# End of a two-layer kernel: gathers two a state, gathered rows weighed on ScalarE, the last batch's rows added on TensorE, the gate in halves of the sequence

## The diff under test

GpSimd issues two gathers in each of states 5 to 11. ScalarE multiplies every gathered row by its gate, in place: quarters 0 and 1 ahead of the last state's decays, 2 and 3 after them. VectorE adds the weighed rows of batch 0 to `X` with four operations of 128x512 in place of 16 of 128x128. The weighed rows of batch 1 are added by TensorE through the identity into the two output banks, one quarter of them ahead of the last products, one behind; `scan_out(1)` adds onto them. Eight matmuls whose result is overwritten follow the first of these. VectorE's last gate is cut by halves of the sequence, and each quarter of `scan_out(1)` waits for its own half.

```diff
@@ gpsimd
                 add(n, 0)
                 add(n, 1)
                 if n > LATE // 2 - 2:
-                    gathers(1)
+                    gathers(2)
             gathers(len(rows))
@@ scalar
+            def weigh_rows(q):
+                act.wait_ge(s_g1[q], 16 * 8)
+                for k in range(2):
+                    for t in range(4):
+                        row = G1b[q // 2][:, 8 * (q % 2) + 4 * k + t, :]
+                        r = nc.scalar.activation(row, row, ACT.Copy, scale=wsel[1 + q // 2][:, k, 4 * (q % 2) + t:4 * (q % 2) + t + 1])
+                r.then_inc(s_gw, 1)
+
-            with act.Fori(LATE, STATE) as n:
+            with act.Fori(LATE, STATE - 1) as n:
                 decay(n, 0)
                 decay(n, 1)
+            weigh_rows(0)
+            weigh_rows(1)
+            decay(STATE - 1, 0)
+            decay(STATE - 1, 1)
+            weigh_rows(2)
+            weigh_rows(3)
@@ tensor
             def scan_out(b):
-                pe.wait_ge(s_yt, 2 * b + 2)
                 if b == 0:
+                    pe.wait_ge(s_yt, 2)
                     pe.wait_ge(s_dr, 8)
                     pe.wait_ge(s_rkr, 3)
                 for q in range(2):
+                    if b:
+                        pe.wait_ge(s_yt, 4 + 2 * q)
                     for t in range(4):
                         tt = 4 * q + t
                         for k in range(2):
                             r = mm(PS[:, OUT_BANK[b] + q, t * P:(t + 1) * P], SRb[b][:, k, tt * P:(tt + 1) * P], w_out[:, k, :],
-                                   start=(k == 0), stop=(k == 1))
+                                   start=(k == 0 and not b), stop=(k == 1), skip_group_check=b > 0)
                     r.then_inc(s_op, 1)
...
+            def add_rows(q):
+                pe.wait_ge(s_gw, q + 1)
+                for k in range(2):
+                    at = 8 * (q % 2) + 4 * k
+                    mm(bank(OUT_BANK[1] + q % 2), ident, GA[:, at:at + 4, :].rearrange("p t d -> p (t d)"),
+                       start=(k == 0), stop=(k == 1), skip_group_check=True)
+
+            def keep_busy(at, number):
+                for _ in range(number):
+                    mm(bank(at), R3[:, 0:P], R3[:, 0:BANK], start=True, stop=True)
+
+            pe.wait_ge(s_sn, 2 * STATE - 1)
+            add_rows(2)
+            keep_busy(OUT_BANK[1] + 1, 8)
             add_y(STATE - 1, 0)
             add_y(STATE - 1, 1)
+            add_rows(3)
             scan_out(1)
@@ vector
-            def combine_second(b):
-                for q in (2 * b, 2 * b + 1):
-                    dve.wait_ge(s_g1[q], 16 * 8)
+            def combine_second():
+                for q in range(2):
+                    dve.wait_ge(s_gw, q + 1)
+                    x = X[:, 4 * q:4 * q + 4, :]
                     for k in range(2):
                         if k:
-                            dve.wait_ge(s_gu, NT + 8 * q + 4)
-                        for t in range(4):
-                            x = X[:, 4 * q + t, :]
-                            stt(x, G1b[q // 2][:, 8 * (q % 2) + 4 * k + t, :], wsel[1 + b][:, k, 4 * (q % 2) + t:4 * (q % 2) + t + 1], x,
-                                ALU.mult, ALU.add).then_inc(s_gu, 1)
+                            dve.wait_ge(s_gu, NT + 2 * q + 1)
+                        at = 8 * q + 4 * k
+                        tt(x, G1b[0][:, at:at + 4, :], x, ALU.add).then_inc(s_gu, 1)
...
+            def gated_second():
+                for hf in range(2):
+                    sl = slice(hf * BANK, (hf + 1) * BANK)
+                    for c in range(2):
+                        dve.wait_ge(s_yp, 2 * (STATE - LATE) - 1 + c)
+                        tt(SR1[:, c, sl], bank(4 + 2 * c + hf), SR1[:, c, sl], ALU.mult).then_inc(s_yt, 1)
...
             dve.wait_ge(s_oe, 2)
-            combine_second(0)
-            gated(1)
-            combine_second(1)
-            dve.wait_ge(s_gu, NT + 32)
+            combine_second()
+            gated_second()
             scan_out(1)
```

More of the change, by code:

```diff
@@ L286, in build @@
         s_gu = sem("gathered_added")
+        s_gw = sem("gathered_weighted")
         s_up = sem("inner_in_psum")
@@ L519, in _ @@
             for q in range(4):
-                sp.wait_ge(*((s_gu, NT + 8 * (q + 1)) if q < 2 else (s_oe, q + 1)))
+                sp.wait_ge(*((s_gu, NT + 2 * (q + 1)) if q < 2 else (s_oe, q + 1)))
                 sp.dma_start(ov[:, 4 * q:4 * q + 4, :], X[:, 4 * q:4 * q + 4, :]).then_inc(s_end, 16)
@@ L1908, in state, with gated_first @@
                     tt(HC[:, c, 0:w], HS[:, c, 0:w], spread[:, 0:w], ALU.mult).then_inc(s_hc, 1)
-            def gated(b):
+            def gated_first():
+                dve.wait_ge(s_ue2, 8)
                 for c in range(2):
-                    if b:
-                        dve.wait_ge(s_yp, 2 * (STATE - LATE) - 1 + c)
[L1914 to L1919, removed]
+                    dve.wait_ge(s_xy[c], 16 * STATE)
+                    tt(SR0[:, c, :], YA0[:, c, :], SR0[:, c, :], ALU.mult).then_inc(s_yt, 1)
+            def gated_second():
+                for hf in range(2):
+                    sl = slice(hf * BANK, (hf + 1) * BANK)
+                    for c in range(2):
+                        dve.wait_ge(s_yp, 2 * (STATE - LATE) - 1 + c)
+                        tt(SR1[:, c, sl], bank(4 + 2 * c + hf), SR1[:, c, sl], ALU.mult).then_inc(s_yt, 1)
             def scan_out(b):
@@ L1940, in _ @@
             bc_parts()
-            gated(0)
+            gated_first()
             take_ranks(2)
```

## What the kernel has to compute

```python
xn = layernorm(x)
# scan, per batch element
u, res = split(xn @ W_in); u = silu(u); delta = softplus(u @ W_delta + b_delta)
h = exp(delta * A) * h + delta * B_t * u          # along the sequence, for 16 states
y = (sum over states of h * C_t + u * D_param) * silu(res)
scan = y @ W_out
# experts
gates = softmax(top2(xn @ gate_w.T))              # 2 experts per token
moe = sum over the 2 experts of gate * (relu(xn @ w1[e].T) @ w2[e].T)
x = x + scan + moe
```

## The kernel as it stood

| | |
|---|---|
| time, median of 3 runs | 732.06 us (729.78 to 733.02) |
| the profiled execution's own time | 730.27 us |
| its span | 728.4 us |
| granted TensorE clock, mean | 0.96 |
| busy: PE, DVE, ACT, POOL | 88%, 73%, 58%, 35% |

### One profiled run, no edit

How to read it: one execution, slowest core, us unless ns; L and a number is a source line. 1 busy time by engine, 2 the same in 40 slices (tenths; PEclk the granted TensorE clock), 3 DMA queues, 4 the chain that set the end, 5 groups by cost and what they waited for, 6 DMA issues and landing times. The chain is left out here.

```text
span 728.4 us, 11177 instructions
## 1 busy us (share of the span) xinstructions
PE 637.4 (88%) x3414; PEld 453.0 (62%) x3414; DVE 531.5 (73%) x787; ACT 421.4 (58%) x870; POOL 256.3 (35%) x195
## 2 busy tenths in 40 slices
PE   3789999999999889867999999997888779988665
PEld 1666777777779866434566666665537778877223
DVE  6484344443444325189899999997999999999998
ACT  1346565565654456667778778783656646756310
POOL 0102120221200025000432743471115867787873
PEclk9789999999999999999999999999899999999899
DMA  8500000000066931021788898889872545554112
GB/s 280 198 1 12 12 9 7 11 11 8 5 182 200 358 105 41 1 68 61 167 215 184 218 244 207 202 227 227 200 165 79 165 126 166 156 141 120 37 43 83
DMA packets 61676, 89.99 MB, mean 124 GB/s; under 512 B 7712, under 2 KB 36256, under 8 KB 61632
## 3 DMA queue, kind: packets, MB, share of 16 engines
q1 hardware_dynamic: 41472, 57.96, 25.3%
q0 software_dynamic: 9408, 26.22, 17.0%
q10 hardware_dynamic: 10752, 5.24, 2.4%
HBM read 54.67 MB, written 14.81 MB: 95 GB/s over the span
## 5 line engine op out<-in xcount | busy, mean ns | idle before, releaser
L1638 DVE TENSOR_REDUCE nmax<-PS 128x1 f32<-128x128 f32 (+7 forms) x128 | 96.4, 753 | 113.4 <-PE PS L1043 112.9
L1071 PE MATMUL PS<-ROOM 128*128 128x512 f32 (+3 forms) x384 | 142.1, 489 | 0.5 <-ACT ROOM L706 0.5
L706 ACT COPY ROOM<-PS 128x512 f32<-128x512 f32 (+1 forms) x192 | 86.1, 485 | 95.0 <-PE PS L1055 94.2
L713 ACT ACTIVATE ROOM<-PS,nmax 128x128 f32<-128x128 f32 (+7 forms) x128 | 95.9, 749 | 29.9 <-DVE nmax L1638 28.0
L1055 PE MATMUL PS<-CST,ROOM 128*128 128x128 f32 x576 | 86.2, 277 | 5.5 <-ACT ROOM L706 5.5
L568 POOL DMA_DIRECT2D ROOM<-ROOM x32 | 28.6, 899 | 172.8 <-DVE ROOM L1733 172.8
L533 POOL DMA_INDIRECT rows_in<-XN,slot x48 | 75.7, 1578 | 27.5 <-DVE slot L1539 14.2
L1071 PEld LDWEIGHTS PS<-ROOM 128*128 128x128 f32 x384 | 65.3, 191 | 30.2 <-issue 26.6
L1040 PE MATMUL PS<-LATER 128*128 128x512 f32 (+2 forms) x192 | 75.1, 501 | 7.7 <-ACT ROOM L713 4.5
L1055 PEld LDWEIGHTS PS<-CST,ROOM 128*128 128x128 f32 x576 | 64.4, 142 | 27.1 <-issue 17.8
L547 POOL TENSOR_TENSOR QL<-ROOM,QH 128x512 fp32r<-128x512 f32 x16 | 20.6, 1287 | 160.2 <-ACT QH L681 160.2
(11 more groups left out here) (182 smaller groups left out, 1219.8 us busy)
## 6 DMA issues: line engine op xcount, KB each, us to landing
ROOM<-bc_rows SPq DMA_DIRECT2D x32, 512.0 KB, 4.3
ROOM<-ROOM POOLq DMA_DIRECT2D x32, 512.0 KB, 6.7
LATER<-in_w SPq DMA_DIRECT2D x48, 256.0 KB, 2.8
ROOM<-in_w SPq DMA_DIRECT2D x32, 321.0 KB, 4.1
rows_in<-zero SPq DMA_DIRECT2D x20, 256.0 KB, 3.2
X<-GA POOLq DMA_DIRECT2D x12, 256.0 KB, 8.5
LATER<-rows_in SPq DMA_DIRECT2D x24, 128.0 KB, 3.1
rows_out<-ROOM ACTq DMA_DIRECT2D x24, 128.0 KB, 2.6
```

The lines of the kernel that those rows point to most:

```text
L706: nc.scalar.copy(dst, src).then_inc(s_ed, 1)
L713: nc.scalar.activation(PR[:, s, 0:nk], sc[:, 0:nk], ACT.Exp, bias=nmax[:, i % 4:i % 4 + 1], accum_out=rsum[:, i:i + 1]).then_inc(s_ex, 1)
L1071: r = mm(PS[:, 6, lo:BANK], V[:, j, :], PT[:, 4 * group + j, lo:BANK], start=j == 0, stop=True, skip_group_check=True)
L1638: nc.vector.tensor_reduce(nmax[:, i % 4:i % 4 + 1], sc[:, 0:(i + 1) * P], AX_X, ALU.max, negate=True).then_inc(s_nm, 1)
```

## On the chip

New time over old: 1.0066, so slower.

| | before | after |
|---|---|---|
| time, median of 37 runs each | 729.78 us (723.99 to 733.25) | 733.87 us (730.98 to 738.62) |
| the profiled execution's own time | 730.27 us | 737.86 us |
| its span | 728.4 us | 736.0 us |

The ratio after to before is 1.0066, 95% interval 1.0052 to 1.0081: some 4.8 us slower by the ratio, 4.1 us by the two medians.

A forecast was written before the change was run, and what follows sets the result against it. VectorE was taken to bound the end, then TensorE after the change; the last add would end at 722.0 instead of 725.4, 3.4 us less, with nothing counted for GpSimd's delay: 728.7 us, range 726.0 to 731.8 us.

The forecast's parts named there:

- VectorE bounds the end, and the new end is 3.4 us shorter: After the last state's product: VectorE loses 9.07 us of combines, gains 2.7 us of adds; TensorE then bounds; 3.4 us less.
- TensorE's last eight identity matmuls: At the kernel's end: 5.35 us after an idle stretch of 4.97 us, 3.60 us if added matmuls keep TensorE at work.
- A gather beside a scan takes 1.89 us: Second gather a state: about 1.25 us of GpSimd's 1.50 us wait, perhaps 1.89 us where it meets VectorE's scan.
- The overrun delays GpSimd's sums: In the states with two gathers: gathers overrunning GpSimd's wait delay sums VectorE needs some 3 us later; counted as nothing.
- The way to the other side: Seven states each wait 1 us for GpSimd's sums: 7 us more, 3.4 us less, about 735.7 us; slower by over 0.5%: 0.09.

## Review

### Why the prediction was wrong

**Main cause.** The second gather a state makes GpSimd late, its two adds then overlap a VectorE scan with both operands in SBUF, and the two exclude each other: that scan goes from 2.27 us to 3.8 us in states 8 to 12 (2.56 us in state 7), and the states take 8.06 us more in all. The end of the kernel gained 2.75 us, so the kernel became slower. Two gathers a state alone, in the old kernel, cost the same 8.1 us in those states and made it 1.0113 times as long; with the scan's second operand moved to PSUM in states 2 to 11, and both gathers kept, no scan of these states was stretched and no gather in them held up; with a short GpSimd addition in place of the second gather the scans stretched all the same, by 1.04 us.

**VectorE bounds the end, and the new end is 3.4 us shorter.** The mechanism held, the size nearly: the stretch behind the last product went from 15.5 us to 12.75 us. What was missing is TensorE's wait of 1.02 us for the last weighed rows, whose gather was late too. Where the gathers were in time (the scan's operand in PSUM) that stretch was 11.5 us. TensorE's last eight identity matmuls took 3.60 us at a granted clock of 1.00, as forecast; no run leaves out the eight matmuls added to keep it at work, so that they were needed is not shown.

**A gather beside a scan takes 1.89 us.** Right for the first one, but that is only the first turn. After the change, states 6 and 7 look so:

```profile
631.98 2.27 DVE L1927 TENSOR_TENSOR_SCAN ROOM<-ROOM 128x1024 f32<-128x1024 f32 x1
633.12 1.89 POOL L540 DMA_INDIRECT XNT<-rows_out,slot  x1 [0.30 <-issue]
...
636.27 4.67 POOL L625 TENSOR_TENSOR ROOM<-ROOM 128x1024 f32<-128x1024 f32 x2
...
640.55 2.56 DVE L1927 TENSOR_TENSOR_SCAN ROOM<-ROOM 128x1024 f32<-128x1024 f32 x1
641.11 2.79 POOL L540 DMA_INDIRECT XNT<-rows_out,slot  x1 [0.16 <-POOL ROOM L625]
```

The gather at 633.12 pushed GpSimd's next turn back by 0.72 us against the scan; in state 7 the adds ran 0.39 us into the scan; the scan then held up the first gather of the pair to 2.79 us, and from then on GpSimd never waited for VectorE in these states: one turn of its work, 10.13 us, became the length of a state.

**"The overrun delays GpSimd's sums, which VectorE needs only some 3 us later, so I count nothing."** This is the step that failed. VectorE indeed never waited for a sum. I followed only the semaphores and had seen the hold-up in one direction, a gather behind a scan. The other direction, a scan behind an add, needs no semaphore and shows as a longer instruction. The trace of the kernel before had it already, in state 1, where the adds follow late scatters (indirect DMAs that GpSimd issues):

```profile
581.40 7.18 DVE L1895 TENSOR_TENSOR_SCAN ROOM<-ROOM 128x1024 f32<-128x1024 f32 x1
581.77 4.66 POOL L624 TENSOR_TENSOR ROOM<-ROOM 128x1024 f32<-128x1024 f32 x2
```

A scan of 2.27 us took 7.18 us and ended 2.15 us behind the adds. The Trainium skill, page "SBUF — State Buffer", section "Summary: rules for kernel authors", states the rule: of a VectorE instruction with two SBUF inputs and a GpSimd instruction that reads SBUF, the one that issues second blocks fully until the first is done. The scans of states 7 to 12 after the change agree: their rows start behind those of the adds, and they end 2.15 to 2.17 us behind them. In state 1 of the kernel before, the scan's row starts 0.37 us ahead of the adds', while a scatter of GpSimd's still ran (580.79 to 581.75), and it is the scan that waits; there the measurement decides.

**The way to the other side.** I priced a loss of 1 us in each of seven states as a wait for GpSimd's sums, 735.7 us. Loss and place were about right, 8.06 us in six states, but the mechanism was another: VectorE waited for no sum. That this path's total, 735.7 us, came near the measured 733.87 us is luck.

**What the second gather was for.** Leaving it out of the change does not help: with one gather a state and all else kept, the states were as before, but the end grew from 15.5 us to 22.5 us, since the last gather is followed by weighing, adding and the output matmuls on three engines, most of TensorE's part at a granted clock of 0.50. That kernel took 736.32 us, 1.0082 times the old one (1.0052 to 1.0111), the whole change 1.0066 times (1.0052 to 1.0081). The intervals overlap, so it is not shown that the change is better with the second gather than without; both are slower than the kernel before.

### What to carry to other kernels

Before giving GpSimd more work beside VectorE, draw both engines' instructions over one period and look for pairs in which VectorE reads two operands from SBUF: slack by semaphores is not the slack that counts there. Look in the trace for instances of one instruction that are longer than their median; a hold-up of this kind is booked as busy time, and the kernel before may show its price already, as it did here. When rows are moved from the engine that could take them late to a chain of three engines, the arrival of the last row can become the critical path: with one gather a state 16.0 us of work followed the last gather.

### What the runs showed of the hardware

- The exclusion is not a sharing: behind an add that ran on for 1.67 us a scan took 1.56 us longer. Behind two adds in a row it waits for both: in state 1 of the changed kernel it starts 0.28 us behind the first add's start, takes 6.54 us and ends 2.16 us behind the second.
- It holds the other way too: a GpSimd addition of 0.81 us, started 0.85 us into such a scan, took 2.01 us.
- GpSimd's indirect gather is held up as well, 2.79 us instead of 0.98 us, ending 0.79 us behind the scan; beside a scan with one operand in PSUM it takes 0.95 to 0.98 us. A gather that starts 0.15 us ahead of the scan is not held up (0.98 us), and the scan takes its 2.27 us.
- The two engines settled into a common period within two states: after 0.72 us of lateness in state 6 the scan took 0.29 us longer in state 7 and 1.56 us longer in each of states 8 to 12.
- TensorE, after standing for 3.25 us, took 3.78 us for four identity matmuls at a granted clock of 0.50 (1.2 GHz); after a stand of 1.02 us the same four took 1.98 us at 1.00 (2.4 GHz).
